# Cross-attention and routed FFN: attention outputs computed transposed, in four column groups of TensorE

## The chip, the cores and the metric

The kernel runs on one core of a Trainium2 chip. The metric is the device time of one execution in microseconds; the time of a version is the median of its runs. Engines are named as in the profile: PE is TensorE (PEld its weight loads), DVE is VectorE, ACT is ScalarE, POOL is GpSimd, SP is SyncE.

## The reference

One transformer layer in fp32 for 32 batches of 100 tokens of width 512, with a context of 722 rows for each batch:

```python
x = x + xattn(layernorm(x), ctx, ctx, mask)      # 16 heads of 32
x = x + ffn(layernorm(x))                        # 8 experts, the best 2 of each token

def xattn(x_q, x_k, x_v, mask):
    Q, K, V = x_q @ Wq.T + bq, x_k @ Wk.T + bk, x_v @ Wv.T + bv    # split into heads
    scores = where(mask, -inf, Q @ K.T / sqrt(32))
    return (softmax(scores) @ V) @ Wo.T + bo
```

The mask hides the first 542 to 722 rows of the context, so most of the context plays no part.

## The kernel before

The kernel has three blocks. Block 1 normalises the tokens, forms all queries, and makes a list of the pairs (batch, chunk of 121 context rows) that have a row left by the mask; with these inputs it has 39 pairs. Block 2 is the attention, one pair after another, and is the only one that the change touches. Block 3 does the output projection and the routed FFN.

Block 2 is written by hand for each engine, with semaphores between them, as a software pipeline over the pairs. n2 is the number of pairs less two, 37, and each engine has a loop of n2 turns, with the first and the last pairs written out around it. In turn i TensorE does, in this order:

- `scores(i + 1)` (L546): 16 products, one for each head, with 32 rows of contraction each, so in four row groups of the array. It waits until ACT has copied the keys of that pair and DVE has read the scores before.
- for r in 0 to 3: `transposes(i, r)` (L556), the softmax weights of four heads, which wait for ACT's exponentials of r; `keys(r)` (L525), a quarter of the key projection of pair i + 2; and, from r = 1 on, `outputs(i, r - 1)` (L567), which multiplies the transposed weights by the values. `outputs(i, 3)` follows.
- `values(i + 2)` (L531): the value projection, 121 x 512.

In `outputs` the transposed weights of a head (121 x 100) are the stationary operand and 32 columns of the values stream past them. The result is 100 tokens x 512 in one bank of PSUM (OPS), heads side by side.

DVE, in turn i: for each r it copies the transposed weights to SBUF (`weights`, L660, into aT) and adds the mask to the scores of the next pair (`masked`, L655); then the maxima of the next pair (L665 to L674), the running sums (L729 to L732), the running output times alpha (L733), plus the outputs from PSUM (L735), the normalised output (L737), which POOL stores, and last the copy of the values of pair i + 2 with their bias (L653). The tile v has three buffers for values. Where a DVE instruction needs the one before it, a semaphore of its own orders them.

ACT, in turn i: it copies the keys of pair i + 2 (L616), waits for the maxima and does the 16 exponentials of pair i + 1, four for each r (L627).

SP loads the context tile twice for each pair, once for the keys and once for the values, and the mask; each load waits until the one before has been used (`refill`, L456). POOL makes the mask term and copies the queries of a pair (`inputs`, L492), and stores the output (L512).

Bank 5 of PSUM serves the value projection (VPS) and the transposes of r = 1 and 3 (TPS), so `transposes(i, 1)` waits until DVE has copied the values (L559).

Of the kernel before, what the change touches and what calls it, by code (L numbers as in the profile page):

```python
# [6 lines left out]
B, TQ, TK, D, H = 32, 100, 722, 512, 16  # L7
DH = D // H
E, CAP = 8, 256
# [36 lines left out]
def cross_attention_and_routed_ffn(nc, x, ctx_tiles, mask_tiles, wq, wk, wv, wo,  # L46
# [12 lines left out]
    with ctx:  # L59
# [3 lines left out]
        def sem(name):  # L63
            return ctx.enter_context(nc.semaphore(name))
# [335 lines left out]
        with p2:  # L400
            def sb2(name, shape, dt=f32):
                return p2.enter_context(nc.sbuf_tensor(name, shape, dt))
# [1 line left out]
            mask_add = sb2("mask_add", [TQ, KW])  # L404
            q_cur = sb2("q_cur", [P, DC, TQ])
            kT = sb2("kT", [P, DC, KW])
            v = sb2("v", [KW, 3, D])
            s_all = sb2("s_all", [TQ, 2, H, KW])
            a_all = sb2("a_all", [TQ, H, KW])
            aT = sb2("aT", [KW, H, TQ])  # L410
            m_tile = sb2("m_tile", [TQ, H])
            m_prev = sb2("m_prev", [TQ, H])
            m_run = sb2("m_run", [TQ, H])
# [22 lines left out]
            s_aps = sem("weights_transposed")  # L436
            s_aT = sem("weights_copied")
            s_warm = sem("warm_ready")
            s_av = sem("outputs_in_psum")
            s_on = sem("outputs_ready")  # L440
            s_o2 = sem("vector_order_2")
# [10 lines left out]
            @block.sync  # L452
            def _(sp):
                n2 = sp.value_load(count[0:1, 1:2], min_val=B - 2, max_val=PAIRS - 2)

                def refill(i):  # L456
                    nxt = sp.value_load(pair_list[0:1, bass.ds(i + 1, 1)], min_val=0, max_val=PAIRS - 1)
                    sp.wait_ge(s_kps, i + 1)
                    sp.sem_inc(s_held, 1)
                    sp.dma_start(keys_in[:, :, :], ctx_tiles[nxt]).then_inc(s_ctx, 16)  # L460
                    sp.wait_ge(s_vps, i + 1)
                    sp.sem_inc(s_held, 1)
                    sp.dma_start(vals_in[:, :, :], ctx_tiles[nxt]).then_inc(s_ctv, 16)
                    sp.wait_ge(s_madd, i + 1)
                    sp.sem_inc(s_held, 1)
                    sp.dma_start(mask_in[:, :], mask_tiles[nxt]).then_inc(s_msk, 16)

                refill(0)
                sp.dma_start(wo_sb[:, :, :], wo).then_inc(s_w["wo"], 16)
                sp.dma_start(bo_sb[:, :], bo.partition_broadcast(P)).then_inc(s_w["bo"], 16)  # L470
                sp.dma_start(gate_sb[:, :, :], gate_w).then_inc(s_w["gate"], 16)
                with sp.Fori(1, E + 1) as i:
                    refill(i)
                    sp.dma_start(w1_sb[:, bass.ds(i - 1, 1), :], w1[:, bass.ds(i - 1, 1), :]).then_inc(s_w["w1"], 16)
                    sp.dma_start(w2_sb[:, bass.ds(i - 1, 1), :], w2[:, bass.ds(i - 1, 1), :]).then_inc(s_w["w2"], 16)
                with sp.Fori(E + 1, n2 + 1) as i:
                    refill(i)

                sp.wait_ge(s_od, 16 * n2 + 16)
                sp.sem_inc(s_held, 1)  # L480
                for t in range(NB):
                    sp.dma_start(a_in[:, t, :], attn_tiles[t]).then_inc(s_ai[t], 16)
                sp.wait_ge(s_ctx, 16 * n2 + 32)
                sp.wait_ge(s_ctv, 16 * n2 + 32)
                sp.wait_ge(s_msk, 16 * n2 + 32)
                sp.sem_inc(s_held, 1)
# [37 lines left out]
            def _(pe):  # L524
# [11 lines left out]
                                         start=(k == 0), stop=(k == DC - 1))  # L536
                    last.then_inc(s_vps, 1)

                def project(i):
                    pe.wait_ge(s_ctx, 16 * i + 16)  # L540
                    for c in range(DC):
                        last = keys(c)
                    last.then_inc(s_kps, 1)
                    values(i)

                def scores(i):  # L546
                    pe.wait_ge(s_k, i + 1)
# [5 lines left out]
                                             start=True, stop=True)  # L553
                    last.then_inc(s_sc, 1)

                def transposes(i, r, last_tile=False):  # L556
                    pe.wait_ge(s_exp, 4 * i + r + 1)
                    if r == 1 and not last_tile:
                        pe.wait_ge(s_v, i + 3)  # L559
                    if r > 1:  # L560
                        pe.wait_ge(s_aT, 4 * i + r - 1)
                    for c in range(DC):
                        last = pe.transpose(ps[0:KW, TPS[r], c * TQ:(c + 1) * TQ], a_all[:, 4 * r + c, :],  # L563
                                            ident[0:TQ, 0:TQ])
                    last.then_inc(s_aps, 1)

                def outputs(i, r):  # L567
                    pe.wait_ge(s_aT, 4 * i + r + 1)
                    if r == 0:
                        pe.wait_ge(s_on, i + 1)  # L570
                    for c in range(DC):
                        h = 4 * c + r
                        last = pe.matmul(ps[0:TQ, OPS, h * DH:(h + 1) * DH], aT[:, 4 * r + c, :],  # L573
                                         v[:, i % 3, h * DH:(h + 1) * DH], start=True, stop=True)
                    return last

                n2 = pe.value_load(count[0:1, 1:2], min_val=B - 2, max_val=PAIRS - 2)
                pe.wait_ge(s_w["wk"], 16)
                pe.wait_ge(s_w["wv"], 16)
                pe.sem_inc(s_v, 1)  # L580
                pe.sem_inc(s_on, 1)
                project(0)
                scores(0)
                project(1)
                with pe.Fori(0, n2) as i:
                    pe.wait_ge(s_sm, i + 1)
                    scores(i + 1)
                    pe.wait_ge(s_ctx, 16 * i + 48)
                    for r in range(4):
                        transposes(i, r)  # L590
                        last = keys(r)
                        if r == 3:
                            last.then_inc(s_kps, 1)
                        if r:
                            outputs(i, r - 1)
                    outputs(i, 3).then_inc(s_av, 1)
                    values(i + 2)

                def weights_and_outputs(i, last_tile):
                    for r in range(4):  # L600
                        transposes(i, r, last_tile)
                        if r:
                            outputs(i, r - 1)
                    outputs(i, 3).then_inc(s_av, 1)

                pe.wait_ge(s_sm, n2 + 1)
                scores(n2 + 1)
                weights_and_outputs(n2, False)
                weights_and_outputs(n2 + 1, True)

            @block.scalar
            def _(act):
# [4 lines left out]
                                              bias=bk_sb[:, c:c + 1])  # L617
                    last.then_inc(s_k, 1)

                def exponentials(i, first=False):  # L620
                    act.wait_ge(s_neg, i + 1)
                    for r in range(4):
                        if not first:
                            act.wait_ge(s_aps, 4 * i - 3 + r)
                        for c in range(DC):
                            k = 4 * r + c
                            last = act.activation(a_all[:, k, :], s_all[:, i % 2, k, :], ACT.Exp, bias=m_neg[:, k:k + 1],  # L627
                                                  accum_out=l_tile[:, i % 2, k:k + 1])
                        last.then_inc(s_exp, 1)
                    act.wait_ge(s_dif, i + 1)  # L630
                    act.activation(alpha[:, i % 2, :], diff[:, :], ACT.Exp).then_inc(s_alp, 1)
# [8 lines left out]
                with act.Fori(0, n2) as i:  # L640

                    act.wait_ge(s_warm, i + 1)
                    act.activation(warm[:, 1:2], warm[:, 0:1], ACT.Exp).then_inc(s_warm, 1)
                    act.wait_ge(s_sc, i + 2)
                    keys(i + 2)
                    exponentials(i + 1)
                exponentials(n2 + 1)

            @block.vector
            def _(dve):  # L650
                def values(i):
                    dve.wait_ge(s_vps, i + 1)
                    dve.tensor_tensor(v[:, i % 3, :], ps[0:KW, VPS, :], ctx_sb[0:KW, 2, :], ALU.add).then_inc(s_v, 1)  # L653

                def masked(i, r):  # L655
                    return dve.tensor_tensor(s_all[:, i % 2, 4 * r:4 * r + 4, :],  # L656
# [19 lines left out]
                def heads(ap):  # L676

                    return ap.rearrange("q (c r d) -> q r c d", c=DC, r=4)
# [22 lines left out]
                    last = masked(0, r)  # L701
                last.then_inc(s_sm, 1)
                maxima(0, early)
                values(1)
                def iteration(i, ahead):
                    k = [0]

# [23 lines left out]
                    then(dve.tensor_tensor(l_run[:, :], l_run[:, :], l_tile[:, i % 2, :], ALU.add))  # L731
                    dve.reciprocal(l_inv[:, :], l_run[:, :])  # L732
                    then(dve.tensor_tensor(heads(o_run[:, :]), heads(o_run[:, :]), spread(now), ALU.mult))  # L733
                    dve.wait_ge(s_av, i + 1)
                    then(dve.tensor_tensor(o_run[:, :], o_run[:, :], ps[0:TQ, OPS, :], ALU.add))  # L735
                    dve.wait_ge(s_od, 16 * i + 16)
                    then(dve.tensor_tensor(heads(o_norm[:, :]), heads(o_run[:, :]), spread(l_inv[:, :]), ALU.mult))  # L737
                    dve.sem_inc(s_on, 1)
                    if ahead > 1:
                        values(i + 2)  # L740
                    assert k[0] == (PER if ahead > 0 else PER - 2)

                with dve.Fori(0, n2) as i:
                    iteration(i, 2)
                iteration(n2, 1)
                iteration(n2 + 1, 0)

# [959 lines left out]
```

## Time and profile before

| | us |
|---|---|
| three runs | 1111.70, 1103.51, 1110.67 |
| median | 1110.67 |
| the profiled execution, its own time | 1108.78 |
| its span, from the first to the last instruction | 1107.2 |
| block 2 in it, from the first key projection to the last output (about) | 132 to 659 |

The profile is of one execution. A start in a timeline is counted from the start of the span. A line of a timeline merges instructions of one kind that follow each other, and gives the start of the first and the time to the end of the last. TensorE shows two records for each fp32 product, called passes here, and one for each transpose. The recorded time of a pass is longer than its share of the engine, as passes overlap; the distance from one start to the next is what it costs.

### The profile page before, as it was taken

What the parts mean: (1) busy time and instruction counts of PE and PEld (TensorE: products, weight loads), DVE (VectorE), ACT (ScalarE), POOL (GpSimd) and SP (SyncE); (2) the same over time, 40 slices, a digit from 0 to 9 for tenths busy, and PEclk for the clock granted to TensorE, in tenths of its full rate; (3) what the DMA queues carried; (4) which work ended last, traced back from release to release, by engine and by line L of the source; (5) the groups of instructions that cost most, each with busy time, mean ns of one, the idle gap of its engine ahead of it and who ended that gap; (6) DMA issues with size and microseconds to landing.
All of it is one profiled execution on the core that took longest, in us unless ns stands there. A gap on an engine that the chain in (4) does not pass through costs nothing. (4 is left out here: it accounts for less than half of the span.)

```text
span 1107.2 us, 25683 instructions
## 1 busy us (share of the span) xinstructions
PE 1015.1 (92%) x6753; PEld 738.0 (67%) x6754; DVE 693.8 (63%) x1490; ACT 429.9 (39%) x1772; POOL 302.5 (27%) x486
## 2 busy tenths in 40 slices
PE   4999999999999999999999958999968879999990
PEld 3566678888777888888777754666545546676660
DVE  3572068878888888888888853567734524333665
ACT  2233055555555555555555532222212222222210
POOL 1010001111111111111111103256627775555650
PEclk9999899999999999999999958999959999999995
DMA  9520044441211211111211114788215553335887
GB/s 220 149 74 16 19 152 142 145 131 52 60 52 52 61 55 56 52 52 53 59 52 52 43 61 151 219 180 148 86 58 93 91 116 117 126 128 164 282 275 294
DMA packets 57209, 121.34 MB, mean 110 GB/s; under 512 B 13706, under 2 KB 24851, under 8 KB 56562
## 3 DMA queue, kind: packets, MB, share of 16 engines
q1 hardware_dynamic: 42098, 82.98, 26.9%
q0 software_dynamic: 14352, 36.61, 12.0%
q10 hardware_dynamic: 720, 1.31, 0.3%
q8 instruction: 15, 0.25, 0.1%
q14 instruction: 24, 0.20, 0.1%
HBM read 86.27 MB, written 36.43 MB: 111 GB/s over the span
## 5 line engine op out<-in xcount | busy, mean ns | idle before, releaser
L627 ACT ACTIVATE a_all<-s_all,m_neg 100x121 f32 (+1 forms) x624 | 237.3, 382 | 88.4 <-DVE m_neg L673 88.4
L527 PE MATMUL ps<-ctx_sb,shared 128*128 128x121 f32 x1248 | 168.2, 279 | 2.1 <-issue 2.1
L527 PEld LDWEIGHTS ps<-ctx_sb,shared 128*128 128x128 f32 x1248 | 153.0, 194 | 2.9 <-issue 2.7
L535 PE MATMUL ps<-shared,ctx_sb 128*121 128x512 f32 x312 | 143.1, 601 | 0.0
L662 DVE COPY aT<-ps 121x400 f32<-121x400 f32 x156 | 89.3, 572 | 64.0 <-PE ps L563 64.0
L573 PE MATMUL ps<-v,aT 121*100 x1248 | 127.4, 251 | 0.0
L573 PEld LDWEIGHTS ps<-v,aT 121*100 121x100 f32 x1248 | 126.3, 174 | 0.1
L627 ACT ACTIVATION_READ_ACCUMULATOR a_all<-s_all,m_neg (+1 forms) x624 | 116.6, 187 | 0.0
L1315 ACT ACTIVATE oT<-ps 128x512 f32<-128x512 f32 x57 | 34.1, 597 | 205.6 <-PE ps L1200 205.6
L1210 PE MATMUL ps<-w_sb,oT 128*128 x456 | 112.8, 392 | 0.8 <-ACT oT L1315 0.8
L1225 PE MATMUL ps<-w_sb,hT 128*128 x228 | 109.9, 605 | 1.5 <-DVE hT L1553 1.5
L563 PE MATMUL ps<-ident,a_all 100*121 100x100 f32 x624 | 104.9, 292 | 6.5 <-ACT a_all L627 3.8
L496 POOL TENSOR_SCALAR mask_add<-mask_in 100x121 f32<-100x121 uint8 x39 | 20.2, 518 | 311.8 <-issue 300.0
L656 DVE TENSOR_TENSOR s_all<-ps,mask_add 100x484 f32 (+1 forms) x156 | 101.5, 652 | 0.3 <-PE ps L552 0.3
L616 ACT ACTIVATE kT<-ps,bk_sb 128x121 f32<-128x121 f32 x156 | 43.5, 362 | 139.4 <-PE ps L527 139.4
L361 PE MATMUL ps<-xT,wq_sb 128*128 128x400 f32 x256 | 92.6, 521 | 0.7 <-ACT xT L317 0.7
L563 PEld LDWEIGHTS ps<-ident,a_all 100*121 100x121 f32 x624 | 80.6, 190 | 18.7 <-DVE v L653 9.6
L1210 PEld LDWEIGHTS ps<-w_sb,oT 128*128 128x128 f32 x456 | 84.9, 197 | 11.8 <-issue 1.6
L535 PEld LDWEIGHTS ps<-shared,ctx_sb 128*121 128x121 f32 x312 | 54.4, 184 | 57.4 <-issue 57.4
L1138 PE MATMUL ps<-wo_sb,oT 128*128 128x512 f32 x200 | 91.4, 600 | 0.0
L1559 DVE TENSOR_TENSOR hn<-ps,shared 128x512 f32<-128x512 f32 x54 | 37.3, 692 | 76.3 <-PE ps L1225 74.7
L671 DVE TENSOR_REDUCE m_tile<-s_all 100x16 f32 (+1 forms) x39 | 84.6, 2170 | 0.0
(228 smaller groups left out, 1300.6 us busy)
## 6 DMA issues: line engine op xcount, KB each, us to landing
ctx_sb<-ctx_tiles SPq DMA_DIRECT2D x78, 242.0 KB, 2.5
a_in<-moe_dram SPq DMA_DIRECT2D x17, 512.0 KB, 4.8
w_sb<-w SPq DMA_DIRECT2D x16, 512.0 KB, 4.7
attn_dram<-o_norm POOLq DMA_DIRECT2D x39, 200.0 KB, 2.5
x_in<-x SPq DMA_DIRECT2D x8, 800.0 KB
a_in<-attn_dram SPq DMA_DIRECT2D x25, 256.0 KB, 4.6
x_res<-x SPq DMA_DIRECT2D x25, 256.0 KB, 3.6
norm_dram<-hn SPq DMA_DIRECT2D x25, 256.0 KB, 4.5
```

The lines of the kernel that those rows point to most:

```text
L361: last = pe.matmul(ps[:, 4 + c, 0:GW], wq_sb[:, k, c * P:(c + 1) * P], xT[:, g % 2, k, :], start=(k == 0), stop=(k == DC - 1))
L527: last = pe.matmul(ps[:, KPS, c * KW:(c + 1) * KW], wk_sb[:, k, c * P:(c + 1) * P], keys_in[:, k, :], start=(k == 0), stop=(k == DC - 1))
L535: last = pe.matmul(ps[0:KW, VPS, :], vals_in[:, k, :], wv_sb[:, k, :], start=(k == 0), stop=(k == DC - 1))
L563: last = pe.transpose(ps[0:KW, TPS[r], c * TQ:(c + 1) * TQ], a_all[:, 4 * r + c, :], ident[0:TQ, 0:TQ])
L573: last = pe.matmul(ps[0:TQ, OPS, h * DH:(h + 1) * DH], aT[:, 4 * r + c, :], v[:, i % 3, h * DH:(h + 1) * DH], start=True, stop=True)
L627: last = act.activation(a_all[:, k, :], s_all[:, i % 2, k, :], ACT.Exp, bias=m_neg[:, k:k + 1], accum_out=l_tile[:, i % 2, k:k + 1])
L656: return dve.tensor_tensor(s_all[:, i % 2, 4 * r:4 * r + 4, :], ps[0:TQ, r, 0:4 * KW].rearrange("q (c k) -> q c k", c=4), mask_add[:, :].u ...
L662: dve.tensor_copy(aT[:, 4 * r:4 * r + 4, :], ps[0:KW, TPS[r], 0:4 * TQ].rearrange("k (c q) -> k c q", c=4)).then_inc(s_aT, 1)
L671: then(dve.tensor_reduce(m_tile[:, :], s_all[:, i % 2, :, :], AX.X, ALU.max))
L1138: last = pe.matmul(ps[:, Y_PS[t % 3], :], oT[:, c, :], wo_sb[:, c, :], start=(c == 0), stop=(c == DC - 1))
L1210: last = pe.matmul(ps[:, U_PS, 0:CAP], tT[:, k, :], w1_sb[:, e, k * CAP:(k + 1) * CAP], start=(k == 0), stop=(k == DC - 1))
L1225: last = pe.matmul(ps[:, D_PS, :], hT4[:, k, :], w2_sb[:, e, k * D:(k + 1) * D], start=(k == 0), stop=(k == HC - 1))
```

## The change

- `outputs` swaps its operands: the 32 columns of values of a head are now stationary (121 x 32), and the transposed weights (121 x 100) stream. Head 4c + r goes to PSUM partitions 32c to 32c + 31, so the four products of one r lie in the four column groups of the array. The result of a pair is transposed: 128 x 400.
- ACT copies this result to SBUF (`copy_outputs`, into the new tile oT_sb), ahead of the exponentials of the next pair, and TensorE turns it back with four transposes (`transposes_back`) into the same bank, from which DVE adds it to the running output.
- In the loop the value projection is that of pair i + 1, no longer i + 2, so v needs one buffer. `transposes(i, 1)` waits for the values of pair i. DVE copies the values ahead of the addition, no longer at the end of the turn. The projection of values(1) ahead of the loop goes, and one comes into the written-out end.
- SP's loads are ordered anew: the keys and the mask of a pair are loaded one turn ahead of its values.

```diff
-            v = sb2("v", [KW, 3, D])
+            v = sb2("v", [KW, D])
+            oT_sb = sb2("oT_sb", [P, 4, TQ])
...
+                def refill_keys(i, nxt):
+                    sp.wait_ge(s_kps, i)
...
+                def refill_values(i, nxt):
+                    sp.wait_ge(s_vps, i)
...
+                def refill_mask(i, nxt):
+                    sp.wait_ge(s_madd, i)
...
+                def refill(i):
+                    nxt = pair(i + 1)
+                    far = pair(i + 2)
+                    refill_keys(i + 2, far)
+                    refill_values(i + 1, nxt)
+                    refill_mask(i + 2, far)
...
-                    if r == 1 and not last_tile:
-                        pe.wait_ge(s_v, i + 3)
+                    if r == 1:
+                        pe.wait_ge(s_v, i + 2)
...
                         h = 4 * c + r
-                        last = pe.matmul(ps[0:TQ, OPS, h * DH:(h + 1) * DH], aT[:, 4 * r + c, :],
-                                         v[:, i % 3, h * DH:(h + 1) * DH], start=True, stop=True)
-                    return last
+                        last = pe.matmul(ps[c * DH:(c + 1) * DH, OPS, r * TQ:(r + 1) * TQ],
+                                         v[:, h * DH:(h + 1) * DH], aT[:, 4 * r + c, :],
+                                         start=True, stop=True)
+                    if r == 3:
+                        last.then_inc(s_ops, 1)
+
+                def transposes_back(i):
+                    pe.wait_ge(s_oc, i + 1)
+                    for r in range(4):
+                        last = pe.transpose(ps[0:TQ, OPS, r * P:(r + 1) * P], oT_sb[:, r, :], ident[:, :])
+                    last.then_inc(s_av, 1)
...
-                project(0)
+                all_keys(0)
+                values(0)
                 scores(0)
-                project(1)
+                all_keys(1)
                 with pe.Fori(0, n2) as i:
...
-                    outputs(i, 3).then_inc(s_av, 1)
-                    values(i + 2)
...
+                    outputs(i, 3)
+                    values(i + 1)
+                    transposes_back(i)
...
                 pe.wait_ge(s_sm, n2 + 1)
                 scores(n2 + 1)
-                weights_and_outputs(n2, False)
-                weights_and_outputs(n2 + 1, True)
+                for r in range(4):
+                    transposes(n2, r)
+                    if r:
+                        outputs(n2, r - 1)
+                outputs(n2, 3)
+                values(n2 + 1)
+                transposes(n2 + 1, 0)
+                transposes(n2 + 1, 1)
+                transposes_back(n2)
+                outputs(n2 + 1, 0)
+                outputs(n2 + 1, 1)
+                transposes(n2 + 1, 2)
+                transposes(n2 + 1, 3)
+                outputs(n2 + 1, 2)
+                outputs(n2 + 1, 3)
+                transposes_back(n2 + 1)
...
+                def copy_outputs(i):
+                    act.wait_ge(s_ops, i + 1)
+                    act.activation(oT_sb[:, :, :], ps[:, OPS, 0:4 * TQ].rearrange("p (r q) -> p r q", r=4), ACT.Copy)\
+                        .then_inc(s_oc, 1)
...
                     keys(i + 2)
+                    copy_outputs(i)
                     exponentials(i + 1)
...
+                    if ahead > 0:
+                        values(i + 1)
                     dve.wait_ge(s_av, i + 1)
-                    then(dve.tensor_tensor(o_run[:, :], o_run[:, :], ps[0:TQ, OPS, :], ALU.add))
+                    then(dve.tensor_tensor(heads(o_run[:, :]), heads(o_run[:, :]),
+                                           ps[0:TQ, OPS, :].rearrange("q (r c d) -> q r c d", r=4, c=DC), ALU.add))
...
-                    if ahead > 1:
-                        values(i + 2)
```

## Rows read from the trace of the kernel before

**Rows 1.** The page: busy time and share of the span of three engines.

```profile
PE 1015.1 (92%) x6753; PEld 738.0 (67%) x6754; DVE 693.8 (63%) x1490; ACT 429.9 (39%) x1772; POOL 302.5 (27%) x486
```

**Rows 2.** Busy us (instructions) of PE, PEld, DVE, ACT, POOL; granted PE clock; DMA.

```profile
162.40:634.00 471.60, 469.79 (x4323) 378.00 (x4323) 383.95 (x758) 269.71 (x1370) 59.15 (x108) 1.00 0.24 69
637.00:657.00 20.00, 16.19 (x91) 15.54 (x90) 13.00 (x29) 8.12 (x44) 0.55 (x1) 0.52 0.23 74
```

**Rows 3.** Timeline of PE in one turn of the loop (start us, us).

```profile
411.43 1.09 PE L552 MATMUL ps<-kT,q_cur 32*100 32x121 f32 x32
412.45 0.67 PE L563 MATMUL ps<-ident,a_all 100*121 100x100 f32 x4
412.95 1.07 PE L527 MATMUL ps<-ctx_sb,shared 128*128 128x121 f32 x8
414.07 0.67 PE L563 MATMUL ps<-ident,a_all 100*121 100x100 f32 x4
414.57 1.07 PE L527 MATMUL ps<-ctx_sb,shared 128*128 128x121 f32 x8
415.48 0.81 PE L573 MATMUL ps<-v,aT 121*100 x8
416.13 0.64 PE L563 MATMUL ps<-ident,a_all 100*121 100x100 f32 x4
...
418.17 0.64 PE L563 MATMUL ps<-ident,a_all 100*121 100x100 f32 x4
...
419.56 1.52 PE L573 MATMUL ps<-v,aT 121*100 x16
420.92 3.67 PE L535 MATMUL ps<-shared,ctx_sb 128*121 128x512 f32 x8
424.52 1.09 PE L552 MATMUL ps<-kT,q_cur 32*100 32x121 f32 x32
```

**Rows 4.** Recorded times of one pass, ns min/median/max, by line.

```profile
L573 PE MATMUL ps<-v,aT x1248: 194/253/354, 153.4 to 656.6; 121*100 x179
L535 PE MATMUL ps<-shared,ctx_sb x312: 592/592/670, 137.8 to 633.5; 128*121 128x512 f32 x156
L552 PE MATMUL ps<-kT,q_cur x1248: 259/262/343, 141.3 to 634.8; 32*100 32x121 f32 x179
L527 PE MATMUL ps<-ctx_sb,shared x1248: 275/275/422, 132.5 to 628.9; 128*128 128x121 f32 x179
```

**Rows 5.** Timeline of DVE from the fourth copy of one turn on.

```profile
418.85 0.57 DVE L662 COPY aT<-ps 121x400 f32<-121x400 f32 x1 [0.90 <-PE ps L563]
...
423.83 0.63 DVE L733 TENSOR_TENSOR o_run<-o_run,alpha 100x512 f32<-100x512 f32 x1
424.49 0.69 DVE L735 TENSOR_TENSOR o_run<-o_run,ps 100x512 f32<-100x512 f32 x1
425.32 0.69 DVE L737 TENSOR_TENSOR o_norm<-o_run,l_inv 100x512 f32<-100x512 f32 x1
426.41 0.69 DVE L653 TENSOR_TENSOR v<-ps,ctx_sb 121x512 f32 x1 [0.40 <-DVE o_norm L737]
427.07 0.57 DVE L662 COPY aT<-ps 121x400 f32<-121x400 f32 x1
...
428.13 0.56 DVE L662 COPY aT<-ps 121x400 f32<-121x400 f32 x1
```

**Rows 6.** Timeline of ACT: the first and the fifteenth of a turn's 16 exponentials.

```profile
423.08 0.40 ACT L627 ACTIVATE a_all<-s_all,m_neg 100x121 f32 x1 [2.20 <-DVE m_neg L673]
...
428.40 0.38 ACT L627 ACTIVATE a_all<-s_all,m_neg 100x121 f32 x1
```

**Rows 7.** ACT's copy out of PSUM in block 1, ns min/median/max.

```profile
L317 ACT ACTIVATE xT<-ps x32: 491/505/527, 15.2 to 104.2; 128x400 f32<-128x400 f32 x32
```

**Rows 8.** DMA issues: KB each, median us from issue to landing.

```profile
ctx_sb<-ctx_tiles SPq DMA_DIRECT2D x78, 242.0 KB, 2.5
```

**Rows 9.** Timeline of PE behind the loop: the last pair's first transposes.

```profile
647.47 1.14 PE L563 MATMUL ps<-ident,a_all 100*121 100x100 f32 x4 [3.40 <-ACT a_all L627]
```

More of the change, by code:

```diff
@@ L438, in cross_attention_and_routed_ffn @@
             s_warm = sem("warm_ready")
+            s_ops = sem("transposed_outputs_in_psum")
+            s_oc = sem("transposed_outputs_copied")
             s_av = sem("outputs_in_psum")
@@ L454, in _, with pair @@
                 n2 = sp.value_load(count[0:1, 1:2], min_val=B - 2, max_val=PAIRS - 2)
-                def refill(i):
-                    nxt = sp.value_load(pair_list[0:1, bass.ds(i + 1, 1)], min_val=0, max_val=PAIRS - 1)
-                    sp.wait_ge(s_kps, i + 1)
+                def pair(i):
+                    return sp.value_load(pair_list[0:1, bass.ds(i, 1)], min_val=0, max_val=PAIRS - 1)
+                def refill_keys(i, nxt):
+                    sp.wait_ge(s_kps, i)
                     sp.sem_inc(s_held, 1)
                     sp.dma_start(keys_in[:, :, :], ctx_tiles[nxt]).then_inc(s_ctx, 16)
-                    sp.wait_ge(s_vps, i + 1)
+                def refill_values(i, nxt):
+                    sp.wait_ge(s_vps, i)
                     sp.sem_inc(s_held, 1)
                     sp.dma_start(vals_in[:, :, :], ctx_tiles[nxt]).then_inc(s_ctv, 16)
-                    sp.wait_ge(s_madd, i + 1)
+                def refill_mask(i, nxt):
+                    sp.wait_ge(s_madd, i)
                     sp.sem_inc(s_held, 1)
                     sp.dma_start(mask_in[:, :], mask_tiles[nxt]).then_inc(s_msk, 16)
+                def refill(i):
[4 more added lines that the diff above has]
+                    refill_mask(i + 2, far)
+                one = pair(1)
+                refill_keys(1, one)
+                refill_mask(1, one)
                 refill(0)
@@ L475, in _ @@
                     sp.dma_start(w2_sb[:, bass.ds(i - 1, 1), :], w2[:, bass.ds(i - 1, 1), :]).then_inc(s_w["w2"], 16)
-                with sp.Fori(E + 1, n2 + 1) as i:
+                with sp.Fori(E + 1, n2) as i:
                     refill(i)
+                refill_values(n2 + 1, pair(n2 + 1))
                 sp.wait_ge(s_od, 16 * n2 + 16)
@@ L537, in values, with all_keys @@
                     last.then_inc(s_vps, 1)
-                def project(i):
+                def all_keys(i):
                     pe.wait_ge(s_ctx, 16 * i + 16)
@@ L543, in project @@
                     last.then_inc(s_kps, 1)
-                    values(i)
                 def scores(i):
@@ L554, in scores, with transposes @@
                     last.then_inc(s_sc, 1)
-                def transposes(i, r, last_tile=False):
+                def transposes(i, r):
                     pe.wait_ge(s_exp, 4 * i + r + 1)
-                    if r == 1 and not last_tile:
-                        pe.wait_ge(s_v, i + 3)
+                    if r == 1:
+                        pe.wait_ge(s_v, i + 2)
                     if r > 1:
@@ L595, in _ @@
                             outputs(i, r - 1)
-                    outputs(i, 3).then_inc(s_av, 1)
-                    values(i + 2)
[L599 to L604, printed above, removed]
+                    outputs(i, 3)
+                    values(i + 1)
+                    transposes_back(i)
                 pe.wait_ge(s_sm, n2 + 1)
                 scores(n2 + 1)
-                weights_and_outputs(n2, False)
-                weights_and_outputs(n2 + 1, True)
+                for r in range(4):
[14 more added lines that the diff above has]
+                transposes_back(n2 + 1)
             @block.scalar
@@ L618, in keys, with exponentials @@
                     last.then_inc(s_k, 1)
-                def exponentials(i, first=False):
+                def copy_outputs(i):
+                    act.wait_ge(s_ops, i + 1)
+                    act.activation(oT_sb[:, :, :], ps[:, OPS, 0:4 * TQ].rearrange("p (r q) -> p r q", r=4), ACT.Copy)\
+                        .then_inc(s_oc, 1)
+                def exponentials(i, first=False, last_tile=False):
                     act.wait_ge(s_neg, i + 1)
                     for r in range(4):
+                        if last_tile and r == 2:
+                            copy_outputs(i - 1)
                         if not first:
@@ L645, in _ @@
                     keys(i + 2)
+                    copy_outputs(i)
                     exponentials(i + 1)
-                exponentials(n2 + 1)
+                exponentials(n2 + 1, last_tile=True)
+                copy_outputs(n2 + 1)
             @block.vector
@@ L652, in values @@
                     dve.wait_ge(s_vps, i + 1)
-                    dve.tensor_tensor(v[:, i % 3, :], ps[0:KW, VPS, :], ctx_sb[0:KW, 2, :], ALU.add).then_inc(s_v, 1)
+                    dve.tensor_tensor(v[:, :], ps[0:KW, VPS, :], ctx_sb[0:KW, 2, :], ALU.add).then_inc(s_v, 1)
                 def masked(i, r):
@@ L703, in _ @@
                 maxima(0, early)
-                values(1)
                 def iteration(i, ahead):
@@ L738, in iteration @@
                     dve.sem_inc(s_on, 1)
-                    if ahead > 1:
-                        values(i + 2)
                     assert k[0] == (PER if ahead > 0 else PER - 2)
                 with dve.Fori(0, n2) as i:
-                    iteration(i, 2)
+                    iteration(i, 1)
                 iteration(n2, 1)
```

## The prediction

> **What bounds the kernel now.** I read the page first: PE is busy for 1015 of 1107 us and no other engine for more than 694 [rows 1]. A busy share alone proves nothing, so I then took the stretches: in the loop of block 2 PE is busy for 469.8 of 471.6 us at the full granted clock (1.00, that is 2.4 GHz), and DVE for 384 [rows 2]. The timeline of PE in one turn shows the same work back to back, from 411.43 to 424.52, so a turn is 13.09 us, with one small hole [rows 3]. The loop is bound by what PE issues. There are 36 steps of a turn from the first turn to the last, and block 2 is the only place that the change touches, so the forecast is 36 times the change of one turn, plus the two ends.
>
> What one turn costs, from start to next start [rows 3]: scores 1.02, four sets of transposes at 0.50 or a little less, keys 0.91 each but 1.12 for the first (here `transposes(i, 1)` waits for DVE's copy of the values: 0.21 too much), outputs 0.65, 0.65 (the second is not shown) and 1.36, together 2.66, and values 3.60.
>
> What sets a pass: in the values the first start to the last end is 3.67 us, the last of the 8 passes takes 0.592, so seven steps take 3.08: 0.44 us for 512 streamed columns, 0.86 ns a column [rows 3, 4]. A stream of 100 columns is then 0.086 us, of 121 0.104, of 128 0.110. In the outputs, (1.52 - 0.253) / 15 is 0.0845 us a pass, though only 32 columns stream, which is 0.028. What takes the time there is the load of 100 stationary columns: 0.845 ns a column, so 32 columns take 0.027 us [rows 3, 4].
>
> What concurrent groups bring: the scores' 32 passes, in four row groups, take (1.09 - 0.259) / 31 = 0.027 us each, or 0.107 for four [rows 3, 4]. That is one stream of 121 columns. So four row groups stream at once, and their loads are hidden.
>
> **The change, part by part.** *Outputs.* 16 products of two passes stay, 32 passes, each now with a load of 32 columns (0.027) and a stream of 100 (0.086). If four column groups run at once as four row groups do, that is 8 rounds of 0.086, 0.69 us. The trace shows no column group, so this is the term with the wide bounds: 0.086 a round from below, and four streams one after another, 0.344, from above. I take 0.086, as the scores are the nearest row.
>
> To this comes the price of going into and out of groups. The scores take 1.02 us for 32 passes of 0.026 (0.104 / 4), 0.83, and the values ahead of them 3.60 for 8 steps of 0.44, 3.52: 0.27 us in all for the one visit that the turn makes now [rows 3]. Bounds: 0.15 (a load of 32 columns in place of 100 stands bare at the entry) to 0.5. I take 0.30. The outputs make three visits a turn (behind the keys of r = 1, of 2, and of 3, where two sets stand together): 0.90. New outputs 0.69 + 0.90 = 1.59 against 2.66: 1.07 us less a turn.
>
> How far the column groups overlap has a figure in the Trainium skill: "TensorE: Matmul & The Clock Gate", "Measured speedup vs the span model", gives 2.38 times for three column groups. At that efficiency, 0.79, a round would be an estimated 0.109 and the sum 6.6 us later; no row here can confirm it.
>
> *Turning back.* Four transposes with loads of 100 columns (0.084) and streams of 128 (0.110): 0.44 by the streams, and 0.50 by the nearest row, a set of four transposes with 121 loaded and 100 streamed columns [rows 3]. I take 0.46, all of it on PE's path. They wait for ACT's copy, which follows the outputs of r = 3; the 3.60 us of values lie between, and the copy takes 0.505 for the same 128 x 400 [rows 7]. So that wait is covered by about 2.9 us.
>
> *ACT.* The copy stands ahead of the exponentials. Those wait 2.20 us for the maxima today [rows 6], and the outputs end before that, so the copy hides there; without cover it would cost 0.5 a turn, 18 us. The loop through ACT is: from the start of the transposes of r = 3 (418.17) to the first exponential (423.08) 4.91 us [rows 3, 6], then 16 exponentials at (428.40 - 423.08) / 14 = 0.38, 6.1 us, and about 0.2 to be seen: 11.2 us a turn. It stays below PE.
>
> *One value buffer.* The values of pair i are copied a turn earlier than `transposes(i, 1)` needs them, so the 0.21 goes. In return DVE's order changes. From the fourth copy of a turn (418.85) to the output times alpha (423.83) it takes 4.98, to the next instruction 0.66; then the values' copy 0.66, the addition 0.83 (424.49 to 425.32), and the normalised output with the turn's end: 1.75 less 0.66 is 1.09 if the end of the loop still hides as today, and up to 1.5 if the sequencer stands bare [rows 5]. So the next turn's first copy starts 8.2 to 8.6 after, and the other three copies and mask additions take 1.06 each (427.07 to 428.13), 3.2. DVE's own round is 11.4 to 11.8 us, under PE's new turn, but not by much. Within a turn: counted from the start of the r = 3 transposes, DVE's first copy is done at 0.68 + 8.2 to 8.6 + 0.57, 9.5 to 9.9. PE asks for it, in `outputs(i, 0)`, at 0.5 + 0.91 + 0.64 + 3.60 + 0.46 + 1.02 + 2 x (0.50 + 0.91), 9.95. The cover is 0.05 to 0.45 us. Each tenth by which it fails costs 3.6 us over the loop; I allow 2 us for it.
>
> *SP and POOL.* Every load waits for the same use as before: keys for pair i + 2 behind the keys of i + 1, values behind the values before. A load lands in 2.5 us [rows 8], and from the end of one turn's keys to the start of the next there are over 5 [rows 3], so nothing comes on the path, though the queue reads two indices a turn in place of one. If the cover went, a turn would wait the rest of 2.5 us. POOL's part is the same.
>
> *The ends.* Ahead of the loop one value projection goes, but the first turn there waits for ACT's exponentials, so I count nothing. Behind the loop PE idled 3.40 us for ACT [rows 9], at a granted clock of 0.52, mostly 1.2 GHz [rows 2]; the value projection that comes in there falls into such a wait, and the copies and transposes back lengthen the chain. I take zero, from 2 less to 3 more.
>
> **The sum.** A turn: -1.07 + 0.46 - 0.21 = -0.82, so 13.09 becomes 12.27. Times 36: -29.5. With 2 for DVE: -27.5. The profiled execution took 1108.8, so 1081 us. That execution lies 1.9 us under the median, 0.2%; the three runs spread over 8 us, and I take 1% for what a measurement can tell from no change.
>
> The likeliest case's own range: visits at 0.15 to 0.50, rounds at 0.086 to 0.109, the turning back 0.44 to 0.54, a wait on DVE up to 0.2, which makes a turn 0.4 to 1.2 shorter: 1066 to 1094.
>
> **The rivals.** *The column groups take turns.* Every stream of the four reads all 121 rows, unlike the row groups, which each read 32 of their own; if the array takes one such stream at a time, 32 x 0.086 is 2.75, with no price of visits 0.09 more than today, with it 0.99 more. With +0.46 - 0.21 a turn is 0.34 to 1.24 longer: 1121 to 1153, 1137 in the middle. For it: nothing here shows two streams over the same rows. Against: the row groups show that the array can run apart. The change loses from a round of 0.19 on.
>
> *The loads don't hide.* Four loads of 32 columns one after another and then the streams: 4 x 0.027 + 0.086 = 0.194 a round, 1.55 for eight, with the visits 2.45. A turn is then -0.21 + 0.46 - 0.21 = +0.04: 1110, no change. Against it: in the keys a pass takes (1.07 - 0.275) / 7 = 0.114 us with a load of 128 columns (0.108) and a stream of 121 (0.104) over the same rows, so a load and a stream do overlap there [rows 3, 4]. The Trainium skill has a rule that would bring this case about ("TensorE: Matmul & The Clock Gate", "The mechanism"): a weight load runs beside a matmul in flight only where its row group differs, and all four groups here have the same rows. Those keys don't follow it, but the groups may.
>
> *DVE becomes the bound.* If visits and rounds cost less than I think, a turn stops at DVE's 11.75: 36 x 1.34 = 48 less, 1060.
>
> **How the numbers follow.** The forecast has 0.64, the column groups by turns 0.18, loads that don't hide 0.12, DVE as the bound 0.06. Faster by over 1% are the forecast and DVE's case: 0.70. Within 1%: 0.12. Slower: 0.18. The range runs from DVE's bound, 1060, to the lower edge of the case by turns, 1122, and leaves out most of that case.
>
> **What would show it.** In the changed profile: a turn of about 12.3 us from scores to scores; two sets of outputs at about 0.5 and one at 0.65, start to next start; a set of transposes back at 0.46 right behind the values, with no wait for ACT; the second transposes of a turn without a wait for the values; DVE idle for little more than 0.5 us a turn. Outputs of 0.9 and more for a set of eight passes would show the groups taking turns, 0.6 to 0.7 the loads. A wait of PE for aT ahead of the first outputs would show that DVE's cover is gone.

## The result, and the profile after

The changed kernel takes 1073.47 us (median of 4 runs, 1071.25 to 1079.48) against 1110.7: a ratio of 0.968, with an interval of 0.963 to 0.973. The forecast was 1081, in the range 1060 to 1122. So the direction and, in the loop, the mechanism were right, and the gain was larger: between the two profiled executions 37.5 us, where the forecast went from 1108.8 to 1081, 27.5 less.

The profiled execution after took 1071.25, its span is 1069.7. First the stretches of block 2 after (the columns are those of [rows 2]): the first turn of the loop, the 36 turns behind it, and the end.

```profile
150.00:165.60 15.60, 13.70 (x124) 10.52 (x124) 8.53 (x20) 10.28 (x46) 1.03 (x2) 0.89 0.43 135
165.62:598.40 432.78, 432.70 (x4465) 320.32 (x4464) 376.37 (x757) 283.85 (x1406) 59.17 (x108) 1.00 0.26 78
603.00:622.00 19.00, 14.03 (x92) 7.25 (x92) 12.78 (x28) 7.74 (x39) 0.55 (x1) 0.71 0.22 72
```

The 36 turns took 471.6 us [rows 2] and now take 432.8: 38.8 less. The whole span became 37.5 shorter, so 1.3 us went back elsewhere: from the first key projection to the second turn it takes 0.6 us more (30.49 against 29.90), the end of block 2 is the same within 0.1, and the rest lies in blocks 1 and 3, which the change does not touch (2.6 more and 1.8 less in these two executions). PE is still busy throughout, at the full granted clock: the same engine is the bound, with less to do. A turn is 12.02 us. This is the timeline of PE in one, to be laid beside [rows 3]:

```profile
418.14 1.09 PE L571 MATMUL ps<-kT,q_cur 32*100 32x121 f32 x32
419.16 0.67 PE L582 MATMUL ps<-ident,a_all 100*121 100x100 f32 x4
419.66 1.07 PE L547 MATMUL ps<-ctx_sb,shared 128*128 128x121 f32 x8
420.57 0.57 PE L582 MATMUL ps<-ident,a_all 100*121 100x100 f32 x4
420.98 1.07 PE L547 MATMUL ps<-ctx_sb,shared 128*128 128x121 f32 x8
421.98 0.38 PE L592 MATMUL ps<-aT,v 121*32 121x100 f32 x8
422.29 0.67 PE L582 MATMUL ps<-ident,a_all 100*121 100x100 f32 x4
422.79 1.07 PE L547 MATMUL ps<-ctx_sb,shared 128*128 128x121 f32 x8
423.80 0.38 PE L592 MATMUL ps<-aT,v 121*32 121x100 f32 x8
...
425.61 0.55 PE L592 MATMUL ps<-aT,v 121*32 121x100 f32 x16
426.09 3.70 PE L555 MATMUL ps<-shared,ctx_sb 128*121 128x512 f32 x8
429.62 0.60 PE L601 MATMUL ps<-ident,oT_sb 128*100 128x128 f32 x4
430.15 1.09 PE L571 MATMUL ps<-kT,q_cur 32*100 32x121 f32 x32
```

From start to next start, a set of outputs now costs 0.31 and the last two together 0.48, 1.10 us a turn against 2.66. The keys ahead of a set cost 1.00 in place of 0.91: the passes of the outputs start 0.09 later behind them than those of before did. The first keys fell from 1.12 to 0.91: the wait for the values is gone. Values and turning back are 3.53 + 0.53, 0.46 more than the values alone.

The passes of the new outputs, from the rows of their line (columns as in [rows 4]):

```profile
L592 PEld LDWEIGHTS ps<-aT,v x1248: 105/109/156, 157.4 to 619.1; 121*32 121x32 f32 x179
L592 PE MATMUL ps<-aT,v x1248: 248/250/377, 157.4 to 619.2; 121*32 121x100 f32 x179
```

As with the passes, the recorded time of a load (0.109) is longer than its share, since the eight loads of a set take 0.16 from the first start to the last end. Eight passes from the first start to the last end take 0.38, of which the last alone is 0.25. One after another at 0.086 they would need 0.60 more than the last; they need 0.13. They run side by side.

DVE over the same turn, to be laid beside [rows 5]:

```profile
417.66 0.63 DVE L777 TENSOR_TENSOR o_run<-o_run,alpha 100x512 f32<-100x512 f32 x1
418.32 0.69 DVE L698 TENSOR_TENSOR v<-ps,ctx_sb 121x512 f32<-121x512 f32 x1
418.93 0.68 DVE L781 TENSOR_TENSOR o_run<-o_run,ps 100x512 f32<-100x512 f32 x1
419.74 0.69 DVE L784 TENSOR_TENSOR o_norm<-o_run,l_inv 100x512 f32<-100x512 f32 x1
421.22 0.57 DVE L707 COPY aT<-ps 121x400 f32<-121x400 f32 x1 [0.79 <-PE ps L582]
...
423.81 0.65 DVE L701 TENSOR_TENSOR s_all<-ps,mask_add 100x484 f32 x1
424.81 0.57 DVE L707 COPY aT<-ps 121x400 f32<-121x400 f32 x1 [0.35 <-PE ps L582]
```

From the normalised output to the next turn's first copy it is 1.48, the upper of my two values: the end of DVE's loop now stands bare. (The view puts the 0.79 ahead of that copy down to PE's transposes, but these had ended at 419.83, before the normalised output did at 420.43, and the same 0.79 stands there in the kernels with one more DVE instruction and with one visit. It goes with the end of DVE's loop; what it consists of, no row shows.) DVE waits for another engine only once a turn, ahead of its fourth copy, where the view shows 0.35. From the mask addition before it to that copy it is 1.00, where it is 0.57 ahead of the second and third, so the wait costs 0.43, and DVE's own round is 12.02 - 0.43, 11.59. (The expectations below take 0.35 and 11.67.)

### The profile page after: what moved, and what is told of

It reads as the page before. It is cut to its first block and busy times, and to the rows that moved or that the text cites. A ratio compares the mean times of both kernels' runs of the same rounds, so it can differ in the third digit from the quotient of the medians.

```text
span 1069.7 us, 25524 instructions
## 1 busy us (share of the span) xinstructions
PE 973.8 (91%) x6909; PEld 670.7 (63%) x6910; DVE 685.0 (64%) x1490; ACT 445.3 (42%) x1811; POOL 304.4 (28%) x486
## 5 line engine op out<-in xcount | busy, mean ns | idle before, releaser
L555 PE MATMUL ps<-shared,ctx_sb 128*121 128x512 f32 x312 | 146.7, 614 | 0.0
L582 PE MATMUL ps<-ident,a_all 100*121 100x100 f32 x624 | 100.6, 284 | 2.9 <-ACT a_all L670 2.4
L361 PE MATMUL ps<-xT,wq_sb 128*128 128x400 f32 x256 | 95.4, 533 | 0.7 <-ACT xT L317 0.7
L532 POOL DMA_DIRECT2D attn_dram<-o_norm x39 | 23.7, 607 | 213.1 <-DVEq L785 213.1
L1108 POOL DMA_INDIRECT moe_dram<-hn,idx_dst x57 | 57.9, 1016 | 74.5 <-DVE hn L1604 46.2
```

Source lines behind the costliest of these rows:

```text
L361: last = pe.matmul(ps[:, 4 + c, 0:GW], wq_sb[:, k, c * P:(c + 1) * P], xT[:, g % 2, k, :], start=(k == 0), stop=(k == DC - 1))
L555: last = pe.matmul(ps[0:KW, VPS, :], vals_in[:, k, :], wv_sb[:, k, :], start=(k == 0), stop=(k == DC - 1))
L1108: pool.indirect_dma_start(out=moe_dram, out_offset=bass.IndirectOffsetOnAxis(ap=idx_dst[:, j:j + 1], axis=0), in_=y_out[:, j, :], in_offse ...
```

## The experiments

Each is an edit of the changed kernel, unless said otherwise. All ratios are against the kernel before, on the same chip.

**All four products of a set in one column group.**

```diff
-                        last = pe.matmul(ps[c * DH:(c + 1) * DH, OPS, r * TQ:(r + 1) * TQ],
+                        last = pe.matmul(ps[r * DH:(r + 1) * DH, OPS, c * TQ:(c + 1) * TQ],
...
-                    then(dve.tensor_tensor(heads(o_run[:, :]), heads(o_run[:, :]),
-                                           ps[0:TQ, OPS, :].rearrange("q (r c d) -> q r c d", r=4, c=DC), ALU.add))
+                    then(dve.tensor_tensor(o_run[:, :], o_run[:, :], ps[0:TQ, OPS, :], ALU.add))
```

> The four products of one r all go to the same column group (32r) instead of four different ones; everything else, the loads, the visits and the turning back, stays. If the gain comes from four column groups streaming at once: the 32 passes of a turn cost 32 x 0.086 = 2.75 us in place of 8 x 0.086 = 0.69, so a turn grows from 12.02 by 2.06 to 14.1 us, and the time from 1071 to about 1145. Rival, that the gain comes from loads of 32 columns in place of 100 and not from the groups: turn 12.0 to 12.2, time 1072 to 1080.

Measured: 1136.28 us, ratio 1.025 (1.023 to 1.027), slower than before the change; a turn of 13.70. The timeline of PE in it:

```profile
402.92 1.07 PE L547 MATMUL ps<-ctx_sb,shared 128*128 128x121 f32 x8
403.92 0.87 PE L592 MATMUL ps<-aT,v 121*32 121x100 f32 x8
404.72 0.67 PE L582 MATMUL ps<-ident,a_all 100*121 100x100 f32 x4
405.23 1.07 PE L547 MATMUL ps<-ctx_sb,shared 128*128 128x121 f32 x8
406.23 1.25 PE L592 MATMUL ps<-aT,v 121*32 121x100 f32 x16
407.41 3.69 PE L555 MATMUL ps<-shared,ctx_sb 128*121 128x512 f32 x8
```

A set of eight passes takes 0.80 here and 0.31 with four groups, with the same loads, streams and visits. (0.87 - 0.25) / 7 is 0.089 a pass, the 0.086 of one stream of 100 columns. So the groups are the gain; the small loads and the swapped operands alone would have lost. The keys ahead of a set cost 1.00 here too, so that part of a visit's price comes with the narrow outputs and not with four groups at once. The turn is 0.4 shorter than I expected, and the last sets show why: those of r = 2 and r = 3 lie in two different groups, stand one behind the other, and take 1.18 in place of two times 0.80. About 0.1 of that is the second visit that is not made (0.80 less 8 x 0.086); but 16 streams one after another would need 1.38 by themselves, so two groups overlapped even here.

**The values' order alone**: the outputs of before, without groups, ACT's copy and turning back; the one value buffer and the new order stay.

```diff
-                        last = pe.matmul(ps[c * DH:(c + 1) * DH, OPS, r * TQ:(r + 1) * TQ],
-                                         v[:, h * DH:(h + 1) * DH], aT[:, 4 * r + c, :],
-                                         start=True, stop=True)
+                        last = pe.matmul(ps[0:TQ, OPS, h * DH:(h + 1) * DH], aT[:, 4 * r + c, :],
+                                         v[:, h * DH:(h + 1) * DH], start=True, stop=True)
...
-                    transposes_back(i)
...
-                    copy_outputs(i)
```

> Only the other half of the change: one value buffer, values(i + 1) in the loop, DVE's value copy ahead of the addition, the new order of loads; the outputs are those of before, no column groups, no turning back. My terms: the wait of the second transposes goes (0.21 forecast; the profile after shows 0.30 with the unprimed load behind it), so a turn of 12.8 to 12.9 us against 13.09, time about 1098 to 1102. Rival, that the reordering carries most of the gain: a turn near 12.0 to 12.3, 1072 to 1080. Rival, that it brings nothing by itself: 13.1, 1109.

Measured: 1108.76 us, ratio 0.999 (0.996 to 1.002): no change, where I had expected 1098 to 1102. The turn was as expected, 12.83, which over 36 turns is 9.4 us. They went back at the start: the first turn took 24.13 us, where the kernel before needs 12.89, and only 2.1 of that was saved ahead of it. The timeline of PE there:

```profile
147.44 1.09 PE L571 MATMUL ps<-kT,q_cur 32*100 32x121 f32 x32 [1.27 <-ACT kT L648]
150.38 1.13 PE L582 MATMUL ps<-ident,a_all 100*121 100x100 f32 x4 [1.85 <-ACT a_all L664]
151.31 1.95 PE L547 MATMUL ps<-ctx_sb,shared 128*128 128x121 f32 x8
...
165.92 5.72 PE L555 MATMUL ps<-shared,ctx_sb 128*121 128x512 f32 x8
```

Keys that take 1.07 in the loop take 1.95 here, values 5.72 in place of 3.67, and the stretches show the granted clock:

```profile
150.00:160.00 10.00, 9.62 (x48) 9.62 (x49) 3.42 (x6) 5.08 (x28) 0.00 (x0) 0.50 0.34 123
160.00:170.00 10.00, 10.00 (x39) 7.67 (x39) 5.21 (x12) 5.04 (x25) 1.04 (x2) 0.50 0.08 26
170.00:180.00 10.00, 10.00 (x107) 8.62 (x105) 6.42 (x12) 2.73 (x16) 0.64 (x1) 1.00 0.46 152
```

PE ran at 1.2 GHz from the first transposes until about 170 us. Ahead of this stood two waits of 1.27 and 1.85 us, one before the turn's scores and one behind them, where the kernel before had the value projection that the change takes out. The second wait itself adds 1.9 us to the turn (from its scores to its first transposes it is 2.94, in the loop 1.02); the other 9.4 are the clock.

The median hides something here. The ten executions of this kernel run from 1100.04 us, at a mean granted clock of 0.962, to 1114.54 at 0.945, nearly in the order of their clocks; the thirteen of the kernel before lie between 0.954 and 0.959. The profiled one, 1108.81, is at 0.951. So "no change" holds for the median alone, and the expected 1098 to 1102 was reached in the execution with the highest clock. Where the others lost theirs is not shown, as only one was profiled.

That led to the next experiment.

**Products that nobody reads, ahead of the loop**, in three kernels: the values' order alone, the changed kernel, and the kernel with one visit (below). They only add work.

```diff
                 all_keys(1)
+                pe.wait_ge(s_v, 2)
+                for k in range(DC):
+                    pe.matmul(ps[:, VPS, :], ident[:, :], wk_sb[:, k, :], start=True, stop=True)
                 with pe.Fori(0, n2) as i:
```

> The kernel with the values' order alone, with the same four products ahead of the loop. Its loop had gained 0.26 us a turn (12.83 against 13.09, 9.4 us in all) and its first turn had lost 11.2 (24.13 against 12.89), at a granted clock of 0.50. If that clock comes of TensorE's idle waits ahead of it: first turn 12.6 to 13.3, time 1097 to 1101. Rival, the loads' order: 24 us again, 1108.

> The changed kernel with the same four products ahead of the loop. By the clock: first turn from 15.57 to about 12.2 to 12.7, time 3 us lower, about 1070.5. By the loads: no change, 1073.5.

> The kernel with one visit, with four products of the size of a value projection (identity times the key weights, into the free PSUM bank, read by nobody) where the value projection ahead of the loop stood. If the first turn is long because TensorE, idle twice there, runs it at 1.2 GHz: the first turn falls from 14.9 to 11.6 to 12.3 us, time 2.5 to 3 us lower, about 1053.5. Rival, that the first turn waits for loads in their new order: no change, 1056, or 1 to 2 us more for the products.

Measured with the values' order alone: 1101.15 us, ratio 0.992 (0.990 to 0.995), at the upper edge of what I expected by the clock; the first turn takes 12.81, at the full granted clock:

```profile
150.00:160.00 10.00, 10.00 (x108) 8.70 (x106) 4.74 (x10) 7.47 (x37) 0.00 (x0) 1.00 0.50 177
160.00:170.00 10.00, 10.00 (x93) 7.58 (x93) 8.37 (x18) 7.09 (x37) 1.68 (x3) 1.00 0.49 150
```

The loads are in the same new order, so they were not the cause: adding 3.6 us of work that nobody reads made this kernel 7.6 us faster (on another chip, where the kernel before took 1109.96 in place of 1109.5).

In the changed kernel the first turn had been this:

```profile
150.05 1.09 PE L571 MATMUL ps<-kT,q_cur 32*100 32x121 f32 x32 [1.27 <-ACT kT L652]
152.99 0.70 PE L582 MATMUL ps<-ident,a_all 100*121 100x100 f32 x4 [1.85 <-ACT a_all L670]
153.49 1.94 PE L547 MATMUL ps<-ctx_sb,shared 128*128 128x121 f32 x8
...
165.62 1.09 PE L571 MATMUL ps<-kT,q_cur 32*100 32x121 f32 x32
```

It fell from 15.57 to 12.05: 1.9 of the 3.5 are the second wait, 1.6 the clock. But the products take 2.1 us more ahead of it, which leaves 1.4; 1070.72 us, ratio 0.966 (0.964 to 0.968), against 0.968, is in that direction and not clear of the spread. That the 1070.5 of the expectation was met is chance: it stood on 3 us, not on 1.4. With one visit the profile shows 1.0 left, and the time, 1055.84 us (ratio 0.952, 0.950 to 0.955), can't be told from that without the products, against the 2.5 to 3 that I had expected: I had left their own time out.

**DVE's copy of the values at the end of the turn again**, in the loop.

```diff
-                    if ahead > 0:
+                    if ahead > 0 and not copy_last:
                         values(i + 1)
...
                     dve.sem_inc(s_on, 1)
+                    if copy_last:
+                        values(i + 1)
```

> The changed kernel, but in the loop DVE copies the values at the end of the turn again. My theory: DVE's round is about the same, but the second transposes of a turn wait for that copy again, now for about 0.35 us more than they would (copy done near 1.3 us after the turn's first transposes begin, wanted at 1.4 to 1.5 before, less the room of the keys), so a turn of 12.2 to 12.5, time 1078 to 1089. Rival, that the copy hides the end of DVE's loop and so gives back what it costs: 12.0, 1072.

Measured: 1084.95 us, ratio 0.978 (0.975 to 0.980), a turn of 12.34, as expected. The wait returned at the turn's second transposes: the first keys take 1.17, from 415.52 to 416.69.

```profile
415.52 1.07 PE L547 MATMUL ps<-ctx_sb,shared 128*128 128x121 f32 x8
416.69 0.64 PE L582 MATMUL ps<-ident,a_all 100*121 100x100 f32 x4
417.17 1.07 PE L547 MATMUL ps<-ctx_sb,shared 128*128 128x121 f32 x8
```

0.26 of wait and 0.07 in the transposes behind it (0.48 against 0.41) make the 0.32, within the rounding. The earlier copy is worth 11 us to the changed kernel.

**Turning back twice**: the four transposes are done a second time.

```diff
-                    for r in range(4):
+                    for r in (0, 1, 2, 3, 0, 1, 2, 3):
                         last = pe.transpose(ps[0:TQ, OPS, r * P:(r + 1) * P], oT_sb[:, r, :], ident[:, :])
```

> The four transposes back are done twice, eight in a turn. If they stand on PE's path, as the prediction says: four more at 0.11 each, 0.43 us a turn, 12.45, time about 1087. Rival, that they hide beside DVE's round or a wait: 12.0, 1072.

Measured: 1090.01 us, ratio 0.982 (0.979 to 0.985), a turn of 12.45: 0.43 more, as expected. The turning back is paid in full.

**ACT's copy twice**, first into a spare tile.

```diff
+                    act.activation(spare[:, :, :], ps[:, OPS, 0:4 * TQ].rearrange("p (r q) -> p r q", r=4), ACT.Copy)
                     act.activation(oT_sb[:, :, :], ps[:, OPS, 0:4 * TQ].rearrange("p (r q) -> p r q", r=4), ACT.Copy)\
                         .then_inc(s_oc, 1)
```

> ACT copies the transposed outputs twice, first into a spare tile. The prediction says that the copy hides in ACT's wait for the maxima (1.81 us left in the profile after, copy 0.52): no change, 12.0 a turn, 1072. Rival, that ACT's loop of 11.2 us with the copy is next to the bound: up to 0.5 a turn more, 1090.

Measured: 1075.29 us, ratio 0.968 (0.964 to 0.971), a turn of 12.02, unchanged, as expected. The copy costs nothing.

**One more instruction on DVE**: the multiplication by alpha again, into a spare tile.

```diff
                     then(dve.tensor_tensor(heads(o_run[:, :]), heads(o_run[:, :]), spread(now), ALU.mult))
+                    dve.tensor_tensor(heads(spare[:, :]), heads(o_run[:, :]), spread(now), ALU.mult)
```

> DVE does the multiplication of the output by alpha once more in each turn, into a spare tile (0.66 from start to next start). By busy time DVE has 1.57 us a turn left (10.45 of 12.02); if that is free room, nothing changes: 12.0, 1072. If DVE's own round is 11.67, as its order and its one wait of 0.35 say: 12.33 a turn, time about 1082.

Measured: 1094.25 us, ratio 0.984 (0.980 to 0.989), a turn of 12.49, longer than either expectation. The timeline of PE shows the place:

```profile
407.08 1.07 PE L548 MATMUL ps<-ctx_sb,shared 128*128 128x121 f32 x8
408.56 0.38 PE L593 MATMUL ps<-aT,v 121*32 121x100 f32 x8 [0.40 <-DVE aT L708]
408.87 0.67 PE L583 MATMUL ps<-ident,a_all 100*121 100x100 f32 x4
```

The first outputs of a turn wait for DVE's first copy, as the prediction named it. The instruction adds 0.61 from its start to the next (the multiplication to the values' copy is 0.66 without it, 1.27 with it), and the turn grew by 0.47. So the cover at that place was 0.14 us, and only that, not DVE's wait later in the turn (0.35 in the view, which fell to 0.21) and still less its 1.57 us without work, was free.

**One visit**: all sets of outputs behind the last keys.

```diff
                         if r == 3:
                             last.then_inc(s_kps, 1)
-                        if r:
-                            outputs(i, r - 1)
-                    outputs(i, 3)
+                    for r in range(4):
+                        outputs(i, r)
                     values(i + 1)
```

> All four sets of outputs stand together behind the last keys: one visit to the column groups a turn in place of three. If each visit costs what the profile after shows (0.10 in the keys ahead and 0.14 in the set): 0.48 less on PE, which then asks for 11.54 a turn; DVE's own round of 11.67 then binds, so a turn of 11.6 to 11.75, time 1055 to 1062. Rival, that a visit has no price of its own (the set is simply 0.31): 12.0, 1072. Rival, that the outputs now come too late for ACT's copy or the values: 12.0 or more.

Measured: 1056.38 us, ratio 0.953 (0.951 to 0.955), a turn of 11.57. This beats both kernels. The timeline of PE:

```profile
411.36 1.07 PE L547 MATMUL ps<-ctx_sb,shared 128*128 128x121 f32 x8
412.38 0.64 PE L582 MATMUL ps<-ident,a_all 100*121 100x100 f32 x4
...
414.19 1.07 PE L547 MATMUL ps<-ctx_sb,shared 128*128 128x121 f32 x8
415.20 0.89 PE L592 MATMUL ps<-aT,v 121*32 121x100 f32 x32
416.02 3.69 PE L555 MATMUL ps<-shared,ctx_sb 128*121 128x512 f32 x8
```

All 32 passes take 0.82 and the keys ahead of them 1.01: 0.92 for the outputs' share, against 1.10 + 3 x 0.10 with three visits. The 0.48 saved on PE became 0.45 a turn, because DVE has no wait left ahead of any copy but the 0.79 at its loop's end: its first copies of two turns start at 400.08 and 411.66, 11.58 apart, which is its own round. It holds PE at the third transposes (the second keys take 1.02 with no visit behind them).

## Why the prediction was right, and where it was off

**The bound.** PE's issue bound the loop before and after; the loop's 36 turns carry the whole gain, 38.8 us where the span fell by 37.5.

**Outputs.** The term rested on the row groups of the scores, for want of a column group in the trace. Shown: a set takes 0.80 in one group, 0.31 in four. The rival by turns is out, with the time it would have had (1136 measured against 1121 to 1153). One set costs 0.31, two together 0.48, four together 0.82: 0.17 for each further set of two rounds, so a round is 0.085, the 0.086 of the forecast, and the loads of the other groups hide too. The rival with the loads bare, 0.194 a round, is out: all these passes have the same 121 rows, and eight of them take 0.13 us beyond the last. The Trainium skill has the rule that speaks for that rival ("TensorE: Matmul & The Clock Gate", "The mechanism": a load beside a matmul in flight only where its row group differs); this trace does not follow it. Nor does it follow the Trainium skill's figure of 2.38 for three groups ("TensorE: Matmul & The Clock Gate", "Measured speedup vs the span model"), by which a round would have been an estimated 0.109. What I mis-sized is the price of a visit, taken as 0.30 and measured as 0.24: sets, keys and transposes give 1.10 + 0.28 + 0.04, 1.42, less 0.69, over three. With that the outputs gave 1.24 a turn where I had 1.07.

**Turning back.** Forecast 0.46, measured 0.46, and 0.43 when doubled. ACT's copy is hidden, also twice.

**The wait for the values.** Forecast 0.21, measured 0.30: I saw the hole ahead of the second transposes and not that their first load also stood bare behind it (0.50 before, 0.41 after). The order's part alone gave 0.26, and putting DVE's copy back costs 0.32.

**DVE.** The cover of 0.05 to 0.45 was 0.14, and the 2 us that I allowed were not needed. DVE's round of 11.4 to 11.8 was 11.59, and the rival with DVE as the bound came true in the kernel with one visit, 1056 against the 1060 that I gave it.

**The ends.** Behind the loop the zero held: from the end of the loop to the last product it is 22.9 us before and after. Ahead of the loop a step failed: I counted nothing, because the first turn waits for ACT there. The projection that went had kept PE at work in those waits. Without it the first turn took 15.57 us in place of 12.89, at a mean granted clock of 0.89. Two waits that cost 1.4 and 1.9 us (1.27 and 1.85 in the view) and 1.6 for the clock stand there against 3.5 for the projection and 0.9 for the shorter turn, a net loss of 0.6. So the zero came out nearly right by luck, as terms that I had not named cancelled: in the kernel with the values' order alone the start lost 9 us net. Filling the place with other work gave 1.4 us back in the changed kernel's profile.

**The sum.** -1.24 + 0.46 - 0.30 is -1.08 a turn, against -0.82 forecast and -1.07 measured: the forecast was 9 us a loop too small, by the price of the visits (6 us) and the wait (3 us). With the 2 us that I allowed for DVE and the 1.3 that went back elsewhere, that is the 10 us between 27.5 and 37.5. The range of the likeliest case was also narrower than its own terms: with all of them at their edges a turn would be from 1.3 shorter to 0.2 longer, and not 0.4 to 1.2 shorter. The measured 1.07 lies inside both.

## What to carry to other kernels

A product with few output columns can spend TensorE's time on its stationary load, as here. Make the narrow side stationary and put four products in four column groups, and a round costs one stream; the swap without the groups loses (1136 us). Each visit to the groups cost about 0.24 us here, so gather the sets into one. An engine's idle time in a loop written in order is not its room: what it can take on is the cover at the place where another engine waits for it, here 0.14 us out of 1.57. Before work is taken out of a wait ahead of a loop, look at what clock the loop then starts with.

## What the runs showed of the hardware

Two sets in two different column groups overlapped although they were issued one behind the other: 16 passes in 1.18 us, where eight in one group take 0.80 and 16 streams of 0.086 would need 1.38.

Two waits of 1.27 and 1.85 us on TensorE, 1.09 us of products between them, were followed by the lower granted clock (0.50) in the first turn of the loop; with 3.6 us of products in that place it stayed at 1.00. How long the lower clock lasted differed between kernels whose waits were the same (most of a turn of 24 us in one, the first part of a turn of 15.6 in another), and ten executions of the first of these had mean clocks from 0.945 to 0.962; no run here settles why.
